# Twelve identity matmuls in TensorE's opening program of a kernel on eight cores

## The edit

TensorE's program gets a function that waits for the constants and multiplies the identity by itself, 128x128 in float32. Its result goes to the first 128 columns of `total[K - 1]`, which nothing reads before the first attention overwrites them. It is called three times in the opening: for nine matmuls ahead of the group means, for one between the folds and for two ahead of the queries.

```diff
+            def warm_up(times):
+                eng.wait_ge(constants_set, CONSTANTS)
+                for _ in range(times):
+                    eng.matmul(total[K - 1][:, 0:P], ident[:, :], ident[:, :], start=True, stop=True)
+
             def fold_queries():
...
+            warm_up(9)
             group_means(0)
             fold_queries()
+            warm_up(1)
             fold_values()
+            warm_up(2)
             queries(0)
             project_values(0)
```

## What the kernel has to compute

```python
def _L0_conv_ref(x, gn_w, gn_b, qkv_w, qkv_b, proj_w, proj_b):
    B, C, H, W = x.shape                                  # 32, 128, 32, 32
    h = _group_norm(x, gn_w, gn_b).reshape(B, C, H * W)   # 32 groups, eps 1e-5
    qkv = jnp.einsum('oc,bcn->bon', qkv_w, h) + qkv_b[None, :, None]
    q, k, v = jnp.split(qkv, 3, axis=1)
    attn = jax.nn.softmax(jnp.einsum('bcn,bcm->bnm', q, k) * C ** (-0.5), axis=-1)
    h = jnp.einsum('bcm,bnm->bcn', v, attn)
    h = jnp.einsum('oc,bcn->bon', proj_w, h) + proj_b[None, :, None]
    return x + h.reshape(B, C, H, W)

x = _L0_conv_ref(x, ...)
t = _to_tokens(x)
t = t + _L1_attn_ref(_ln_t(t))        # softmax of squared cosines, times the tokens
t = t + _L1_ffn_ref(_ln_t(t), ...)    # shared expert and the best 2 of 8 routed experts
```

## Baseline

| what | value |
|---|---|
| time, median of 3 runs | 392.61 us (392.07 to 392.65) |
| the profiled execution's own time | 393.69 us |
| its span, slowest core (core 7) | 391.8 us |
| spans of all cores | 386.1 to 391.8 us |
| mean granted TensorE clock, core 7 and core 0 | 0.982 and 0.996 |
| TensorE matmul busy | 363.2 us, 93% of the span |
| TensorE's share of the chain that ended last | 76% |
| VectorE busy, ScalarE busy | 213.8 us, 194.8 us |

### Its profile

One profiled execution on the slowest core, in us unless ns is written; L12 is line 12 of the kernel. 1 busy time (PEld: TensorE's weight loads), 2 busy tenths in 40 slices (PEclk: granted clock), 3 DMA queues, 4 the chain that ended last, 5 costly groups with the idle time before them and its releaser, 6 DMA issues.

```text
span 391.8 us, 6131 instructions; the slowest of 8 cores (386.1 to 391.8 us)
## 1 busy us (share of the span) xinstructions
PE 363.2 (93%) x2437; PEld 323.2 (82%) x2437; DVE 213.8 (55%) x571; ACT 194.8 (50%) x272; POOL 54.8 (14%) x54
## 2 busy tenths in 40 slices
PE   1789998999999999898999999798999999999796
PEld 1679987899898999676999999676999899778575
DVE  2463639765904783868601763767510614886533
ACT  1466536384963646446373655345374874315130
POOL 2020005000500022025200010025000100050031
PEclk9999999999999999989999999989999999999699
DMA  3430020001100000018100000028100000290093
GB/s 87 116 82 2 27 61 24 0 21 49 41 2 0 2 0 2 1 52 214 60 2 3 0 2 0 3 37 183 54 2 0 2 0 3 23 194 29 30 177 93
DMA packets 12268, 16.42 MB, mean 42 GB/s; under 512 B 4112, under 2 KB 5584, under 8 KB 12240
## 3 DMA queue, kind: packets, MB, share of 16 engines
q1 hardware_dynamic: 11264, 15.71, 16.7%
q10 hardware_dynamic: 976, 0.33, 0.4%
HBM read 13.80 MB, written 2.23 MB: 41 GB/s over the span
## 4 chain that ended last, share of the span: by engine, by line
PE 76%; DVE 10%; DMA 4%; ACT 4%; issue 3%; POOL 1%; SPq 1%; DVEq 0%; POOLq 0%
PE total L731 15%; PE total L702 12%; PE slot L629 7%; PE slot L630 7%; PE slot L632 7%; PE slot L689 6%; PE total L787 6%; PE slot L623 4%; PE slot L625 3%; PE slot L624 3%; DMA combine_rows<-combine_scratch 2%; DVE negmax L957 2%; DMA image<-in_x 1%; PE slot L673 1%; ACT e L477 1%
## 5 line engine op out<-in xcount | busy, mean ns | idle before, releaser
L957 DVE TENSOR_REDUCE negmax<-slot 128x1 f32<-128x1024 f32 x32 | 39.1, 1220 | 51.2 <-PE slot L632 50.9
L731 PEld LDWEIGHTS total<-x,e 128*128 128x128 f32 x512 | 61.2, 192 | 2.1
L702 PE MATMUL total<-values,e0T 128*128 128x128 f32 x512 | 62.7, 276 | 0.0
L702 PEld LDWEIGHTS total<-values,e0T 128*128 128x128 f32 x512 | 61.1, 192 | 1.6
L731 PE MATMUL total<-x,e 128*128 128x128 f32 x512 | 61.5, 275 | 0.0
L477 ACT ACTIVATE e<-slot,negmax 128x1024 f32<-128x1024 f32 x32 | 35.7, 1117 | 49.7 <-DVE negmax L957 49.4
L490 ACT ACTIVATE e<-slot 128x1024 f32<-128x1024 f32 x32 | 32.6, 1019 | 33.8 <-PE slot L632 33.8
L516 ACT ACTIVATE silu<-slot 128x512 f32<-128x512 f32 x32 | 19.1, 598 | 40.0 <-PE slot L625 40.0
L465 ACT ACTIVATE e0T<-slot 128x1024 f32<-128x1024 f32 x32 | 32.7, 1022 | 10.3 <-PE slot L689 10.1
L689 PE MATMUL slot<-ident,e 128*128 128x128 f32 x256 | 33.5, 274 | 3.4 <-ACT e L477 2.8
L492 ACT ACTIVATE e<-e 128x1024 f32<-128x1024 f32 x32 | 33.9, 1060 | 1.0
(11 more groups left out here) (168 smaller groups left out, 600.0 us busy)
## 6 DMA issues: line engine op xcount, KB each, us to landing
combine_rows<-combine_scratch SPq DMA_DIRECT2D x32, 256.0 KB, 8.3
image<-in_x SPq DMA_DIRECT2D x8, 256.0 KB, 4.1
imageT<-in_x_tokens SPq DMA_DIRECT2D x4, 512.0 KB, 5.5
out<-tokens SPq DMA_DIRECT2D x8, 256.0 KB, 2.0
hidden<-in_L_ffn_W_gate SPq DMA_DIRECT2D x1, 256.0 KB, 6.6
hidden<-in_L_ffn_W_up SPq DMA_DIRECT2D x1, 256.0 KB, 6.6
routed_down<-in_L_ffn_W_down SPq DMA_DIRECT2D x4, 64.0 KB, 2.0
hidden<-in_L_conv_qkv_w ACTq DMA_DIRECT2D x1, 192.0 KB, 5.0
```

What stands on the lines that cost most here:

```text
L702: last = eng.matmul(total[k][:, tile(j)], e0T[:, t % 2, tile(m)], values[:, m, :], start=(m == 0), stop=(m == T - 1))
L731: last = eng.matmul(total[k][:, tile(j)], e1[:, t % RING, tile(i)], x1[n % 2][:, t, :], start=(t == 0 and j == 0), stop=(t == T - 1 and j ...
L957: eng.tensor_reduce(negmax[:, t:t + 1], whole(slot), AX.X, ALU.max, negate=True).then_inc(max_done, 1)
```

## Measured

About level: a run takes 0.49% less time than it did.

| | before | after |
|---|---|---|
| time, median of 8 runs each | 392.98 us (392.07 to 394.53) | 391.64 us (390.66 to 392.04) |
| ratio after to before, 95% interval | | 0.9951 (0.9936 to 0.9967) |
| profiled execution, its own time | 393.69 us | 391.73 us |
| its span on the slowest core | 391.8 us (core 7) | 389.9 us (core 2) |
| mean of the eight cores' spans in it | 388.7 us | 387.5 us |

The account below looks back on a forecast made before the run. The opening was taken as bound by one chain from first image through group means to queries at the lower clock. Queries 1.2 us and group means 0.2 us less: 392.6 - 1.4 = 391.2 us, range 389.8 to 392.6.

Parts of the forecast that it names:

- The opening is one chain: Opening: image, VectorE statistics, group means at 8.10 us, normalising and six query matmuls bind, the queries 0.43 us apart.
- Nine matmuls at 0.43 us end near 7.1 us and delay nothing: Ahead of the group means: nine identity matmuls fill idle time, ending before the group means start at 8.10 us.
- The queries take 1.2 us less and the group means 0.2 us less: Opening: if the clock stays up, six queries save 6 x 0.20 = 1.2 us, group means about 0.2 us.
- Whether the clock stays up is the weak point: Opening, through the sparse folds: if the clock falls back, nothing is gained and the time is about 392.5 us.
- Little is given back: Attention after the opening: bound by TensorE, so little of the 1.4 us saving should be lost; no separate size given.
- A later stretch at the lower level may come or go: Later TensorE pauses: the shift may add a 1.5 us low-clock stretch, 394.0 us with the gain lost, or remove one.
- the forecast 1.4 us: Whole kernel: total predicted saving, from queries and group means in the opening, taking 392.6 to 391.2 us.
- the sum's main term: Opening: the six query matmuls at the higher clock level take 1.2 us less.

## Review

### Why the prediction was right, and where it was too smooth

Main cause of the measured outcome, 391.64 us after 392.98 before: the identity matmuls raise TensorE's clock ahead of the first image, and where it stays up the six query matmuls run 0.23 us apart instead of 0.43 us, on the one chain that everything later hangs on. With only the three small matmuls (one between the folds of the weights, two ahead of the queries) the kernel took 393.01 us and with only the nine 392.71 us, where the kernel before took 393.09 us on that chip: no measurable difference. With both it took 391.64 us and, run again on another chip, 391.74 us after 393.05. This cause accounts for 0.9 to 1.0 us of the 1.6 us by which the mean of the eight cores' spans fell.

1. *The opening is one chain through image, statistics, group means, normalised image and queries, at the lower clock level.* Right. Every core of before had its queries 0.43 us apart, and with the clock up the scores started 8.4 us behind the group means instead of 9.9.

2. *Nine matmuls at 0.43 us end near 7.1 us and delay nothing on the one core that was read, core 7.* Close: they ended between 6.9 and 7.5 us. That core has a late image, though. On early ones the nine held the group means up, by as much as 0.65 us; on the mean of the cores these stood 0.20 us behind their sums, after 0.05 before. Thirteen in place of nine, with the other three kept, show the term once it grows: the clock was up for the queries on seven cores, the group means stood 1.05 us behind their sums, and the time was 392.60 us, not measurably better than before.

3. *The queries take 1.2 us less and the group means 0.2 us less, 1.4 us in all, if the clock stays up.* Right in size where it does: 1.5 us from group means to scores. The Trainium skill, "TensorE: Matmul & The Clock Gate", section "Part 1: The HAM clock gate (the "warmup" mystery)", gives 1.2 GHz for the cold state of this clock and 2.4 GHz for the warm one; the traces agree in that the same shape took 0.43 us at one level and 0.23 us at the other.

4. *Whether the clock stays up is the weak point; the sum took it as up.* This step was treated as yes or no for the kernel, and it is yes or no for each core in each execution. In two traces of the change 9 of 16 cores had all queries at the higher level, 6 at the lower and 1 changed in the middle. On five of the six it had risen and fell again, at 9.7 to 10.6 us; on the sixth it had not risen. On the five TensorE had been idle for 1.05 to 1.81 us ahead of the group means, on the nine that kept it for 0 to 1.24 us: the two overlap, so the length of that idle time alone does not decide. All five are cores whose image came late, with the sums ready at 8.20 us or later; but two cores with sums at 8.11 and 8.66 us kept it. In both traces the slowest core is among them, and in the first it saved 0.2 us in the opening, not 1.4. The Trainium skill, same page and section, says that the number of matmuls that run before the clock rises varies from run to run of one kernel. The cores of a single execution here differ in the same way: the nine matmuls alone raised the clock ahead of the queries on five cores and not on three.

5. *Little is given back, since what follows is bound by TensorE.* Consistent with the runs, but not shown by itself. The mean of the cores' spans fell by 1.6 us (standard error 0.2) where the opening shortened by about 1.0 us. With thirteen, two and seven matmuls at the three places it fell by 0.7 us where the opening shortened by 0.9 us; with thirteen ahead and none elsewhere it did not fall, though the opening shortened by 0.6 us.

6. *A later stretch at the lower level may come or go.* Such stretches come and go from core to core, before as after. The clock lost in them was 3.9 and 3.3 us per core in two traces of the change against 4.8 us before. That may hold the remaining 0.6 us, which would mean that a partial gain in the opening and a bonus later add up to the forecast 1.4 us. It is not settled: the kernel with thirteen matmuls ahead, one and two lost 3.3 us there, and its mean span fell by only 0.4 us.

So 391.2 us was near 391.64 us for a reason that was right in kind, but the closeness is partly luck: the sum's main term reached only 9 of 16 cores, and of the 1.6 us on the mean of the cores some 0.6 us came from something whose cause is not shown.

### What to carry to other kernels

Idle matrix time ahead of the first data can be spent on raising the clock, but it has to be followed by fillers in the gaps up to the first long matmuls: here nine or thirteen matmuls without them and three fillers without the nine gained nothing that could be measured, and nine with the three gained 0.4 to 0.5%. The number ahead is bounded by the earliest arrival of the data, since the next real matmul queues behind them; with four more ahead the gain was no longer measurable, although more cores had the clock up. In a program on eight cores read the effect on every core, and above all on the ones that end last, since a mean clock or a single core hides which of them kept it.

### What was not expected of the hardware

The granted clock fell in the middle of work: on core 0 of the change at about 9.7 us, after 1.27 us of idle time that had ended 1.5 us earlier, and TensorE was busy in 0.48 of the 0.5 us from 9.0 us on. That idle time is short beside those at three later falls on core 7 of the kernel before. One of them came in the middle of work too, at 165.8 us, 1.3 us behind an idle time of 1.90 us; the second at 254.6 us, 0.6 us behind one of 2.27 us; the third at 363.8 us, 2.2 us into one of 3.69 us.

The profile's views of the granted clock read 1.00 from the start of every trace until the first fall, also where the queries ran 0.43 us apart. In the opening the level has to be read from the distances of the matmuls.

Full rate for the queries is not enough. With thirteen ahead and no fillers six cores had it, and on three of these the clock then fell at the very end of the queries or in the value projection; the time, 393.16 us, was that of before.
